# Window attention and a box ratio on one core: the order of work in a slot becomes an order over a pair of slots

## What was changed

The order of the work in a slot is another one on TensorE, ScalarE, VectorE and GpSimd, and some work moves by one or more slots. On TensorE, V's values, the products with V and the scores come first in an even slot; in an odd slot scores and products with V come last. Between them lies all that uses the full width. The functions are as before but for two added waits, which the moved work needs. Cut to TensorE, VectorE and the constants; ScalarE and GpSimd are reordered likewise:

```
-LOAD_AT, FILL_AT, STATS_AT, HIGH_AT, LOW_AT = -78, -50, -49, -27, -27
+LOAD_AT, FILL_AT, STATS_AT, HIGH_AT, LOW_AT = -78, -50, -49, -25, -31
-Y_AT, PAIR_AT, FOUR_AT, BOX_AT = 45, 46, 47, 48
-SQ_AT, DEEP_AT, WIDE_AT, RATIO_AT, OUT_AT, STORE_AT = 49, 50, 51, 52, 53, 54
+Y_AT, PAIR_AT, FOUR_AT, BOX_AT = 47, 42, 47, 48
+SQ_AT, DEEP_AT, WIDE_AT, RATIO_AT, OUT_AT, STORE_AT = 48, 50, 51, 52, 53, 54
 TensorE:
             for s in range(FIRST_SLOT, END_SLOT + 1):
-                for j in steps(s + 1):
-                    scores(j)
-                for j in steps(s - 3):
-                    times_v(j)
                 wait_for_statistics(s)
                 for U in units(s, V_AT):
                     values(U)
+                for j in steps(s - 3) if s % 2 == 0 else []:
+                    times_v(j)
+                for j in steps(s + 1) if s % 2 == 0 else []:
+                    scores(j)
                 for U in units(s, FILL_AT):
                     turn_x(U)
+                for G in groups(s, WIDE_AT):
+                    wide_squares(G)
+                for G in groups(s, DEEP_AT):
+                    deep_squares(G)
                 for U in units(s, TURN_O_AT):
                     turn_o(U)
-                for j in steps(s - 1):
+                for G in groups(s, WIDE_AT):
+                    deep_y(G)
+                for j in steps(s - 1) if s % 2 == 0 else []:
                     turn_scores(j)
+                for j in steps(s - 1) if s % 2 == 1 else []:
+                    turn_scores(j)
+                for m in images(s, NORM1["weights"]):
+                    norm_weights(m)
+                for U in units(s, PROJ_AT):
+                    project_o(U)
                 for G in groups(s, RATIO_AT):
                     turn_x1(G)
-                for U in units(s, PROJ_AT):
-                    project_o(U)
                 for U in units(s, QK_AT):
                     qk(U)
-                for G in groups(s, DEEP_AT):
-                    deep_squares(G)
-                for G in groups(s, WIDE_AT):
-                    wide_squares(G)
-                    deep_y(G)
+                for j in steps(s + 1) if s % 2 == 1 else []:
+                    scores(j)
+                for j in steps(s - 3) if s % 2 == 1 else []:
+                    times_v(j)
...
-                for m in images(s, NORM1["weights"]):
-                    norm_weights(m)
 VectorE:
+                for U in units(s, X1_AT):
+                    add_residual(U)
+                for U in units(s, X1_STATS_AT):
+                    if U % UNITS < UNITS - 1:
+                        stats_of_x1(U)
+                for G in groups(s, RATIO_AT - 1):
+                    scale_boxes(G)
+                for U in units(s, O_AT):
+                    invert_sums(U)
                 for m in images(s, NORM1["fold"]):
                     fold(m)
-                for j in steps(s + 1):
-                    add_bias(j)
+                for G in groups(s, RATIO_AT - 1):
+                    scale_squares(G)
                 for G in groups(s, RATIO_AT):
-                    scale_squares(G)
-                    scale_boxes(G)
                     ratio(G)
-                for U in units(s, X1_AT):
-                    add_residual(U)
+                for U in units(s, O_AT):
+                    divide_o(U)
                 for G in groups(s, OUT_AT):
                     result(G)
-                for U in units(s, QK_AT + 1):
-                    low_k(U)
-                for U in units(s, STATS_AT):
-                    stats_of_x(U)
-                for j in steps(s + 1):
-                    maximum(j)
-                for U in units(s, QK_AT):
-                    low_q(U)
-                for U in units(s, O_AT):
-                    invert_sums(U)
-                    divide_o(U)
                 for U in units(s, X1_AT):
                     if U % UNITS == UNITS - 1:
                         stats_of_x1(U)
-                for U in units(s, X1_STATS_AT):
-                    if U % UNITS < UNITS - 1:
-                        stats_of_x1(U)
+                for j in steps(s + 1) if s % 2 == 1 else []:
+                    add_bias(j)
+                for j in steps(s + 1) if s % 2 == 0 else []:
+                    add_bias(j)
+                for U in units(s, QK_AT + 1):
+                    low_k(U)
+                for U in units(s, QK_AT):
+                    low_q(U)
+                for U in units(s, STATS_AT - 1):
+                    stats_of_x(U)
+                for j in steps(s + 1) if s % 2 == 0 else []:
+                    maximum(j)
+                for j in steps(s + 1) if s % 2 == 1 else []:
+                    maximum(j)
...
```

## The program it belongs to

```
x: (32, 56, 56, 96) float32
x = x + window_attention(group_norm(x))   # 7x7 windows, shifted by 3, 12 heads of 8, bias table, mask
x = x + box_ratio(group_norm(x))

# window_attention, per window of 49 tokens and per head
qkv  = xw @ qkv_w.T + qkv_b
attn = softmax(q * d**-0.5 @ k.T + bias + mask)
out  = (attn @ v) @ proj_w.T + proj_b
# box_ratio
s     = sum of 5 neighbours along the width
num   = sum of 20 neighbours along the channels of s*s
denum = norm * (sum over 20 channels of the sum over 5 columns of x*x)
ratio = num / denum, with 1.0 for nan
```

## Baseline

| what | value |
|---|---|
| time, median of 3 | 3611.63 us (3610.34 to 3615.45) |
| profiled execution, time | 3613.01 us |
| profiled execution, span | 3611.2 us |
| TensorE busy, matmuls | 3276.2 us, 91% |
| TensorE busy, weight loads | 2706.7 us, 75% |
| VectorE busy | 2786.7 us, 77% |
| ScalarE busy | 2404.7 us, 67% |
| GpSimd busy | 2280.6 us, 63% |
| granted TensorE clock, mean | 0.986 of full speed |

### One profiled run, no edit

How to read it: one execution, slowest core, us unless ns; L and a number is a source line. 1 busy time by engine, 2 the same in 40 slices (tenths; PEclk the granted TensorE clock), 3 DMA queues, 4 the chain that set the end, 5 groups by cost and what they waited for, 6 DMA issues and landing times.

```text
span 3611.2 us, 146776 instructions
## 1 busy us (share of the span) xinstructions
PE 3276.2 (91%) x60544; PEld 2706.7 (75%) x60544; DVE 2786.7 (77%) x4882; ACT 2404.7 (67%) x4705; POOL 2280.6 (63%) x2522
## 2 busy tenths in 40 slices
PE   3899999999999999999999999999999999999997
PEld 2777777777777777777777777777777777777775
DVE  4778778778787787787787787877877877777773
ACT  2566666666666666666667666666666676766664
POOL 3566666666666666666666666666666666666653
PEclk9999999999999999999999999999999999999995
DMA  3323333333333333333333333333333333332220
GB/s 78 85 73 84 77 79 82 81 78 81 82 77 79 87 75 80 85 77 79 86 74 80 84 78 79 85 77 79 84 81 78 82 81 77 81 85 65 70 56 23
DMA packets 385692, 280.19 MB, mean 78 GB/s; under 512 B 261927, under 2 KB 384904, under 8 KB 385032
## 3 DMA queue, kind: packets, MB, share of 16 engines
q1 hardware_dynamic: 385032, 270.81, 30.6%
HBM read 39.35 MB, written 38.54 MB: 22 GB/s over the span
## 4 chain that ended last, share of the span: by engine, by line
PE 38%; DVE 31%; issue 17%; SPq 8%; ACT 5%; DVEq 1%; POOL 0%; DMA 0%; ACTq 0%; POOLq 0%
DVE T L808 6%; PE pS L454 6%; PE pO L481 5%; PE pM L504 5%; DVE MX L815 5%; SPq L317 4%; PE pP L466 4%; PE pM L566 4%; PE pM L555 4%; DVE O L845 4%; DVE X L857 3%; PE pM L494 3%; SPq L325 3%; DVE numt L900 3%; DVE pM L887 3%
## 5 line engine op out<-in xcount | busy, mean ns | idle before, releaser
L1036 POOL TENSOR_TENSOR T<-T,MX 128x588 f32<-128x588 f32 x1024 | 1213.7, 1185 | 1231.5 <-DVE MX L815 1231.5
L808 DVE TENSOR_TENSOR T<-pS,table 128x588 f32<-128x588 f32 x1024 | 784.1, 766 | 540.6 <-PE pS L454 535.3
L481 PE MATMUL pO<-V,P 128*49 128x18 f32 x24576 | 723.4, 197 | 134.3 <-DVE O L845 134.1
L481 PEld LDWEIGHTS pO<-V,P 128*49 128x49 f32 x24576 | 693.4, 126 | 173.3 <-issue 129.3
L466 PE MATMUL pP<-K,T 113*128 113x113 f32 x6144 | 793.3, 265 | 1.1 <-ACT P L656 0.6
L815 DVE TENSOR_REDUCE MX<-T 128x12 f32<-128x588 f32 x1024 | 768.7, 751 | 2.1
L656 ACT ACTIVATE P<-pP 128x588 f32<-128x588 f32 x1024 | 675.8, 660 | 127.3 <-PE pP L466 94.3
L466 PEld LDWEIGHTS pP<-K,T 113*128 113x128 f32 x6144 | 622.3, 141 | 17.9 <-issue 1.1
L454 PE MATMUL pS<-KE,QS 128*64 128x196 bf16 (+1 forms) x8192 | 474.4, 234 | 15.9 <-DMA KE<-KS 14.9
L646 ACT ACTIVATE V<-pM 49x384 f32<-49x384 f32 x512 | 264.6, 517 | 317.2 <-PE pM L436 310.1
L454 PEld LDWEIGHTS pS<-KE,QS 128*64 128x64 bf16 x8192 | 290.4, 109 | 235.4 <-issue 164.3
(11 more groups left out here) (94 smaller groups left out, 5960.2 us busy)
## 6 DMA issues: line engine op xcount, KB each, us to landing
KE<-KS SPq DMA_DIRECT2D x512, 147.0 KB
KS<-knh SPq DMA_DIRECT2D x768, 49.0 KB, 2.0
QS<-qnh SPq DMA_DIRECT2D x768, 49.0 KB
out<-tok_out SPq DMA_DIRECT2D x384, 84.0 KB
tok_in<-x SPq DMA_DIRECT2D x224, 84.0 KB
KS<-knl SPq DMA_DIRECT2D x384, 49.0 KB, 2.0
QS<-qnl SPq DMA_DIRECT2D x384, 49.0 KB
tok_in<-x SPq DMA_DIRECT2D x224, 63.0 KB
```

What stands on the lines that cost most here:

```text
L481: mm = pe.matmul(pO[64 * w:64 * w + L, col:col + VC], P32[j % 3][:, 2 * h + w, :], V[U % 2][:, 2 * p + w, h, :, :], start=True, stop=True)
L808: dve.tensor_tensor(T[j % 4][:, :, 0:L].rearrange("p (b h) k -> p b h k", b=2), pS[:, :, 0:HALF].rearrange("p b (h k) -> p b h k", k=L), t ...
L1036: pool.tensor_tensor(t, t, MX[j % 4][:, :].unsqueeze(2).broadcast_to([128, HEADS, L]), ALU.subtract).then_inc(shifted, 1)
```

## A guess before measuring

The prediction took TensorE to bound the kernel in its steady part. From 3611 us it took 97 for changes of width and 148 for waits, giving 3366, rounded up to 3375 us, range 3270 to 3500.

## Measured

Run time went down by 6.1%.

The changed kernel takes 3390.73 us (median of 4 runs, 3382.73 to 3398.26) against 3610.99 us before (4 runs), a ratio of 0.9388 with a 95% interval of 0.9364 to 0.9412: 220 us less. The profiled execution took 3382.73 us, its span is 3380.9 us, the mean granted clock 0.982 of full speed.

What follows compares the result with a forecast made beforehand.

Steps and rivals of the forecast that it cites:

- The term for the changes of width: TensorE's switches between 64-column and full-width products: four instead of eight per unit, about 0.1 us each, saving 97 us.
- The term for the waits: TensorE's three waits for VectorE in the steady part: some 60% of 246 us would come back, 148 us.
- That the pairs give the division room: On pO, nearly a whole pair of slots instead of one between units' products; part of the 148 us.
- The way to the other side: Scores too close for the bias add freeing pS, old waits staying: 410 us lost, about 3920 us; chance of slower 0.06.

## Review

### Why the prediction was right

The forecast of 3375 us lay 16 us under the measured 3390.73, and its range of 3270 to 3500 held it.

**The main cause.** TensorE bounds this kernel, and the change gave it back 0.92 us of 13.60 per unit of four steps: 0.45 us of idle time and 0.48 us of busy time, 115 and 121 us over 256 units. The idle half are three waits of TensorE for VectorE (the division that frees pO, the residual, numt), 140.3 us of 2,000 before, of which 0.2 us is left in the changed kernel, less the new waits that came up. Of the busy half some 90 us are the price of changing between 64-column and full-width products, an estimate from two readings. The first is the number of changes in a unit, which fell from 8 to 4.5. The second is the price of one. With a full-width product of one column put between 64-column work, four changes a unit more, the kernel took 3550.96 us; with the same product among full-width work it took 3430.11. That is 121 us for 1024 changes, 0.118 us each, though waits shift between the two as well; in their timelines a change costs 0.08 to 0.12 us, 0.10 in the mean. What is left of the busy half, about 0.13 us a unit, fits the part of a wait that the profile calls busy (0.17 us of the wait for the division in every unit before), but no run shows it by itself.

The page "TensorEngine Tiling (Array Packing)" of the Trainium skill, section "Tiling Modes" (its key properties), says that changing the tiling mode drains TensorE. It gives no duration; the 0.10 us per change are in keeping with it, though no run here shows what TensorE does in that time.

**The term for the changes of width** was 97 us, from a cost of about 0.1 us each, read off two places in the timeline of the kernel before, and four changes fewer in a unit. The cost was right. The number was a little too high: 3.5 fewer, because a product of the group norm still comes twice an image between the products with V of two slots. At 0.10 us that makes some 90 us.

**The term for the waits** was 148 us, 60% of 246. Idle time fell by 115 us, and with the part of the waits that counts as busy it may be some 145, by the estimate that 90 of the steady part's 236 us are changes of width. The mechanism held, but that the size fits so well is partly luck: no row gave the 60%, the three waits vanished altogether, and it was others that took so much back. The reason given for what would stay, that VectorE at 85% would make waits of its own, was half right: VectorE is at 85% (1701.83 of 2,000 us), but the largest wait left is for ScalarE's links of the group norms (25.8 us), and the next is for VectorE's result (23.5 us), which itself waits for the store of an earlier one (31.3 us in all). TensorE now waits at the front of an even slot for the norm's last reading of a shared bank.

**That the pairs give the division room** was not needed to take that wait away. With the division alone put first on VectorE, and TensorE's order untouched, the wait was gone as well, yet the kernel took 3612.75 us, no less than before: TensorE's idle time fell from 0.96 to 0.74 us per unit, but pauses of up to 2.2 us for the residual came up, the granted clock in the stretch fell from 1.00 to 0.96, and busy time rose from 12.64 to 12.94 us per unit. So a wait taken away is not yet a gain; here it was one only as part of an order without long pauses. In the two one-sided orders told next the wait was gone too, and both were slower than before.

**The way to the other side**, that the scores of an odd slot's end and of the next slot's front follow each other too closely for the bias add on pS, did not happen. The add ends 1.30 us after the first scores begin, and the second come 2.0 us after the first in one pair and 2.45 us in another. It was a fair risk, though: with TensorE's old order and VectorE's new one the kernel took 4074.23 us, and TensorE waited 304.6 of 2,000 us for that add. With TensorE's new order and the others' old one (but for the place of the bias add in odd slots, without which it would stop for ever) it took 4985.29 us, at a granted clock of 0.81. The change is one order over four engines: neither side of it gained alone.

**What stays open.** That a change of width costs about 0.1 us is shown; how the rest of the busy time's fall divides is not. That the fall in idle time needed this very order of the other engines is not shown either: only one-sided orders and single moves were tried. With the transposes of the even slot put right behind the scores, as many changes of width as in the changed kernel, the time was 3464.71 us, because 77.7 of 2,000 us went into a wait for ScalarE's copy of the box sums that the transposes had covered; so much hangs on one place in the order.

### What to carry to other kernels

Where a full TensorE works now on 64-column and now on full-width products, count the changes and read their price from the timeline: the start of the first product after the change less the usual distance of starts before it; here each was worth 0.08 to 0.12 us, and grouping by width gave some 90 us of a gain of 220 without a changed product. Don't take the profile's busy time for work alone: the first part of a wait stands in it. Grouping makes the same operation come twice in quick succession and then not for long, so every engine that feeds or empties it has to be put in the new order at the same time, and half of such a change can be much worse than none. When a wait goes and the time stays, look at the granted clock and at the longest waits rather than at their sum.

### What the runs showed of the hardware that was not expected

- A change between 64-column and full-width products is not free and shows as no idle time: TensorE counts as busy throughout. Two changes around a one-column product added 0.17 us in one slot's timeline and 0.24 in another's, and with 1024 of them the time was 121 us longer, the shifted waits included.
- Pauses of about 2 us cost more than themselves. In the kernel with the division first, after a pause of 2.18 us the granted clock was 0.50 from 1524 to 1530 us, which is 1.2 GHz of 2.4, and 24 products with V took 1.16 us instead of 0.70. All 18 such pauses of the 2,000 us came with a fall of the clock. The kernel before had pauses of at most 1.0 us in its steady part and a clock of 1.00 there. A long pause is not the only thing that a fall can come with: in the kernel with the one-column product between 64-column work the clock was at 0.50 for 65 us of the 2,000, and no pause there was longer than 1.5 us. Why is open.
- The Trainium skill's page "TensorE: Matmul & The Clock Gate", section "Part 1: The HAM clock gate", names two states of the clock that one sees, 1.2 and 2.4 GHz. The trace agrees: around that pause all windows have 0.50 but those in which the clock changes (0.90 and 0.89), and the steady part of the kernel before has 1.00.
